# Count matrix of a graph network: groups of three chunks, closed by their own last product, and a run's chunk number and count packed in one word

### Which function is being tuned?

```python
src = randint(200000, 0, 6250)
dst = minimum((6250 * uniform(200000) ** 2.0).astype(int32), 49999)
order = argsort(dst, stable=True); src, dst = src[order], dst[order]
...
h = relu(layernorm(x)); x = x + L0(h, edge_attr_16, src, dst)   # two rounds: segment_sum, then a GRU cell
h = relu(layernorm(x)); x = x + L1(h, edge_index)               # two graph convolutions
h = relu(layernorm(x)); x = x + L2(h, edge_index, edge_attr_16) # mean over the neighbours
h = relu(layernorm(x)); x = x + L3(h, edge_index, edge_attr_32) # an edge network, then a GRU cell
```

### Which lines change?

A group has three chunks instead of two. The first group of a run is split around the further ones: two of its products come first, then the further groups, then its third product, which closes the accumulation; the one-column product with zeros is gone. Operand buffer `i` is therefore released by ScalarE, when it has seen the closed bank, and no longer by TensorE. The operands are laid out chunk by chunk, and each key is stored twice side by side. ScalarE computes the keys of all chunks for the first two tiles, and after that only those of the next tile's range, in blocks of 48 chunks. VectorE loads one word a run and takes it apart into first chunk (low 11 bits) and count with two register operations; TensorE still loads its 16 counts.

```diff
-GW = 2
+GW = 3
+LO_BITS = 11
+LO_BASE = 1 << LO_BITS
...
-        key_pairs = late[:, :].bitcast(f16).rearrange("p (c j) -> p c j", j=GW)
+        keys = late[:, :].bitcast(f16).rearrange("p (c a) -> p c a", a=2)
...
-        oh_lo = [a.bitcast(bf16).rearrange("p (s j) -> p s j", j=GW) for a in lo_words]
+        oh_lo = [scr[:, lo_at + u * GW * P // 2:lo_at + (u + 1) * GW * P // 2].bitcast(bf16).rearrange(
+            "p (j s) -> p j s", j=GW) for u in range(GS)]
...
-        def load_windows(eng, t, first):
+        def load_windows(eng, t, row):
             _, vals = nc.values_load_multi_w_load_instructions(
-                win_tab[0:1, ds(t, 1), first:2, :].rearrange("o t a w -> o (t a w)"), engines=[eng.engine],
...
+                win_tab[0:1, ds(t, 1), row:row + 1, :].rearrange("o t a w -> o (t a w)"), engines=[eng.engine],
...
+        def first_and_more(eng, packed):
+            return [nc.s_assert_within(eng.snap(r), 0, last, ...)
+                    for r, last in ((packed & (LO_BASE - 1), CH - 1), (packed >> LO_BITS, GWMAX - 1))]
...
-            def tile_keys(t, b):
-                act.activation(key_pairs[:, b * CHP:(b + 1) * CHP, 0], lokey, ACT.Identity, bias=neg_base[:, ds(t, 1)])
-                act.activation(key_pairs[:, b * CHP:(b + 1) * CHP - 1, 1], lokey[:, 1:], ACT.Identity,
-                               bias=neg_base[:, ds(t, 1)]).then_inc(s_keys, 1)
+            def tile_keys(before, b):
+                lo, n = load_range(act, before, (6, 7))
+                with act.Fori(0, n) as g:
+                    c = first_chunk(act, lo, g, RBG * 2 * SC, CH - 1)
+                    act.activation(keys[:, ds(c + b * CHP, RBG * 2 * SC), :], bc(lokey[:, ds(c, RBG * 2 * SC)], 2),
+                                   ACT.Identity, bias=neg_base[:, ds(before + 1, 1)])
+                act.drain().then_inc(s_keys, 1)
...
                     act.sem_inc(s_win, -1)
+                    act.sem_inc(s_woh[w % GF], 1)
...
-                        def group(u):
-                            pe.wait_ge(s_wsem, 1)
-                            pe.sem_inc(s_wsem, -1)
-                            for j in range(GW):
-                                m = pe.matmul(bank_w[i][:, 0:WC], oh_lo[u][:, :, j], oh_hi[:, u, j, :],
-                                              start=u < GF and j == 0, stop=False)
-                            m.then_inc(s_woh[u], 1)
-                        group(i)
+                        pe.wait_ge(s_wsem, 1)
+                        pe.sem_inc(s_wsem, -1)
+                        product(i, 0, start=True)
+                        for j in range(1, GW - 1):
+                            product(i, j)
                         with pe.If(more):
                             with pe.Fori(0, more):
                                 for u in (GF, GF + 1) if dense else (rest,):
-                                    group(u)
-                        pe.matmul(bank_w[i][:, 0:1], zrow_h[0:1, 0:P], zrow_h[:, 0:1], start=False,
-                                  stop=True).then_inc(s_win, 1)
+                                    pe.wait_ge(s_wsem, 1)
+                                    pe.sem_inc(s_wsem, -1)
+                                    for j in range(GW):
+                                        m = product(u, j)
+                                    m.then_inc(s_woh[u], 1)
+                        product(i, GW - 1, stop=True).then_inc(s_win, 1)
...
-                for i, rest, k, lo, more in load_windows(v, t, 0):
+                for i, rest, k, packed in load_windows(v, t, 0):
+                    lo, more = first_and_more(v, packed)
...
-                        v.tensor_tensor(oh_lo[u], iota_w[:, k, :, :],
-                                        key_pairs[:, ds(c + b * CHP, 1), :].broadcast_to([P, P, GW]), ALU.is_equal)
-                        v.tensor_tensor(oh_hi_i[:, u, :, :, :],
+                        v.tensor_tensor(oh_lo[u].rearrange("p j (s a) -> p j s a", a=2),
+                                        iota_w[:, k, :, :].unsqueeze(1).broadcast_to([P, GW, P // 2, 2]),
+                                        keys[:, ds(c + b * CHP, GW), :].unsqueeze(2).broadcast_to([P, GW, P // 2, 2]),
+                                        ALU.is_equal)
+                        v.tensor_tensor(oh_hi_i[u],
                                         src_hot[:, ds(c, GW), :].unsqueeze(3).broadcast_to([P, GW, NT, 2]),
                                         dst_word[:, ds(c, GW), :].unsqueeze(2).broadcast_to([P, GW, NT, 2]),
                                         ALU.mult).then_inc(s_wsem, 1)
```

More of the change, by code:

```diff
@@ L72 @@
 GWMAX = -(-(CH + GW) // GW)
+LO_BITS = 11
+LO_BASE = 1 << LO_BITS
+assert CH < LO_BASE
 TC = NT * P
@@ L145, in gnn @@
         dst_i = late[:, CHP:2 * CHP].bitcast(i32)
-        key_pairs = late[:, :].bitcast(f16).rearrange("p (c j) -> p c j", j=GW)
-        tile_tab = sb("tile_tab", [1, NT + 1, 7], i32)
+        keys = late[:, :].bitcast(f16).rearrange("p (c a) -> p c a", a=2)
+        tile_tab = sb("tile_tab", [1, NT + 1, 8], i32)
         win_tab = x_flat[0:1, 0:2 * NW].bitcast(i32).rearrange("o (t a w) -> o t a w", a=2, w=WT)
@@ L209, in gnn @@
         dst_word = build_part(CHB * 2).rearrange("p (c k) -> p c k", k=2)
[L210 to L215, removed]
-        oh_lo = [a.bitcast(bf16).rearrange("p (s j) -> p s j", j=GW) for a in lo_words]
-        iota_w = scr[:, NT * F16 + 2 * NW:NT * F16 + 2 * NW + WT * P * GW // 2].bitcast(f16).rearrange(
-            "p (w s j) -> p w s j", w=WT, j=GW)
+        iota_at = NT * F16 + 2 * NW
+        lo_at = iota_at + WT * P // 2
+        hi_at = lo_at + GS * GW * P // 2
+        HI = GW * WC // 4
+        iota_w = scr[:, iota_at:lo_at].bitcast(f16).rearrange("p (w s a) -> p w s a", w=WT, a=2)
+        oh_lo = [scr[:, lo_at + u * GW * P // 2:lo_at + (u + 1) * GW * P // 2].bitcast(bf16).rearrange(
+            "p (j s) -> p j s", j=GW) for u in range(GS)]
+        hi_words = [stat_w[:, VW + u * HI:VW + (u + 1) * HI] for u in range(GS - 1)] + [scr[:, hi_at:hi_at + HI]]
+        oh_hi_i = [a.bitcast(i32).rearrange("p (j s k) -> p j s k", j=GW, k=2) for a in hi_words]
+        oh_hi = [a.bitcast(f8).rearrange("p (j c) -> p j c", j=GW) for a in hi_words]
         last_rows = scr[:, 0:NT * F16].rearrange("p (t f) -> p t f", f=F16)
@@ L454, in all_visits @@
                         visit(n0 + m, m, *regs)
-        def load_windows(eng, t, first):
+        def load_windows(eng, t, row):
             _, vals = nc.values_load_multi_w_load_instructions(
-                win_tab[0:1, ds(t, 1), first:2, :].rearrange("o t a w -> o (t a w)"), engines=[eng.engine],
[L460 to L464, removed]
+                win_tab[0:1, ds(t, 1), row:row + 1, :].rearrange("o t a w -> o (t a w)"), engines=[eng.engine],
+                min_val=0, max_val=LO_BASE * GWMAX + CH, skip_runtime_bounds_check_because="chunk numbers and counts")
+            return [(k % GF, GF + k % 2, k, v) for k, v in enumerate(vals)]
+        def first_and_more(eng, packed):
+            return [nc.s_assert_within(eng.snap(r), 0, last, skip_runtime_bounds_check_because="the search bounds it")
+                    for r, last in ((packed & (LO_BASE - 1), CH - 1), (packed >> LO_BITS, GWMAX - 1))]
         def load_range(eng, t, which=(0, 1)):
-            lim = [(0, CH - 1), (1, GMAX), (0, NT * GMAX), (1, SMAX), (1, RBMAX), (1, RBG), (0, CH - 1)]
+            lim = [(0, CH - 1), (1, GMAX), (0, NT * GMAX), (1, SMAX), (1, RBMAX), (1, RBG), (0, CH - 1), (1, RBMAX)]
             k0, k1 = which[0], which[-1] + 1
@@ L810, in _, with all_keys @@
             act.preload_act_table(ACT.Copy)
-            def tile_keys(t, b):
-                act.activation(key_pairs[:, b * CHP:(b + 1) * CHP, 0], lokey, ACT.Identity, bias=neg_base[:, ds(t, 1)])
-                act.activation(key_pairs[:, b * CHP:(b + 1) * CHP - 1, 1], lokey[:, 1:], ACT.Identity,
-                               bias=neg_base[:, ds(t, 1)]).then_inc(s_keys, 1)
+            def all_keys(t, b):
+                return act.activation(keys[:, b * CHP:(b + 1) * CHP, :], bc(lokey, 2), ACT.Identity,
+                                      bias=neg_base[:, t:t + 1])
+            def tile_keys(before, b):
[5 more added lines that the diff above has]
+                act.drain().then_inc(s_keys, 1)
             def build_tile(b):
@@ L831, in _ @@
             act.sem_inc(s_build, -1)
-            tile_keys(0, 0)
+            all_keys(0, 0).then_inc(s_keys, 1)
+            all_keys(1, 1)
+            act.drain()
             with act.Fori(0, NT // 2) as i:
-                tile_keys(i * 2 + 1, 1)
+                tile_keys(i * 2, 1)
                 build_tile(0)
-                tile_keys(i * 2 + 2, 0)
+                tile_keys(i * 2 + 1, 0)
                 build_tile(1)
@@ L1140, in build_tile, with product @@
                     for i, rest, _, more in load_windows(pe, t, 1):
```

(29 more changed lines are left out.)

### What did one profiled run look like?

One profiled execution on the slowest core, in us unless ns is written; L12 is line 12 of the kernel. 1 busy time (PEld: TensorE's weight loads), 2 busy tenths in 40 slices (PEclk: granted clock), 3 DMA queues, 4 the chain that ended last, 5 costly groups with the idle time before them and its releaser, 6 DMA issues. The chain is left out here.

```text
span 5318.6 us, 103510 instructions
## 1 busy us (share of the span) xinstructions
PE 3587.5 (67%) x26816; PEld 2610.7 (49%) x26817; DVE 2917.9 (55%) x7720; ACT 1103.0 (21%) x2165; POOL 2092.1 (39%) x2644
## 2 busy tenths in 40 slices
PE   4455177677677598998988984455555566666666
PEld 3444112222222198898988973344344444444455
DVE  5444777666666555342123234555566666666775
ACT  1222113445667601221000110000000000000002
POOL 4555510000000001211111116777777777777771
PEclk6555588888877699999999985555555555555557
DMA  3000000000111153343544432222233333333330
GB/s 131 0 0 0 2 8 25 31 31 37 44 44 50 81 185 115 107 159 134 169 168 159 163 111 67 63 68 68 66 72 70 71 72 73 75 76 73 77 78 22
DMA packets 173664, 404.76 MB, mean 76 GB/s; under 512 B 47902, under 2 KB 109481, under 8 KB 172809
## 3 DMA queue, kind: packets, MB, share of 16 engines
q1 hardware_dynamic: 52409, 259.35, 13.7%
q10 hardware_dynamic: 69360, 91.59, 6.4%
q0 software_dynamic: 51680, 51.82, 5.5%
HBM read 359.52 MB, written 43.07 MB: 76 GB/s over the span
## 5 line engine op out<-in xcount | busy, mean ns | idle before, releaser
L701 POOL DMA_INDIRECT scr<-ptable,src_i x1566 | 1523.4, 973 | 481.5 <-issue 398.3
L670 POOL COPY late<-late 128x256 f32<-128x256 f32 (+1 forms) x65 | 25.8, 398 | 2243.8 <-POOLq L668 2243.8
L1040 PE MATMUL ps_front<-scr,arena 128*128 128x192 bf16 x7203 | 611.8, 247 | 65.9 <-PEq L1038 65.9
L1040 PEld LDWEIGHTS ps_front<-scr,arena 128*128 128x128 fp8e4 x7203 | 600.4, 98 | 75.9 <-issue 73.8
L910 ACT ACTIVATE arena<-arena 128x384 f32<-128x384 f32 x309 | 161.6, 523 | 1860.9 <-ACTq L909 1860.9
L1657 DVE TENSOR_TENSOR stat_w<-arena 128x196 int32 x1350 | 480.3, 356 | 1.2 <-issue 1.2
L962 PE MATMUL ps_front<-arena 128*128 (+1 forms) x930 | 176.5, 362 | 437.8 <-PEq L960 437.8
L962 PE MATMUL ps_back<-arena 128*128 x924 | 175.4, 362 | 398.5 <-PEq L960 398.5
L1148 PE MATMUL ps_front<-stat_w,cand 128*128 128x392 fp8e4 x784 | 242.5, 398 | 296.1 <-PEq L1146 293.8
L1040 PE MATMUL ps_front<-arena 128*128 128x192 bf16 x4802 | 405.6, 247 | 25.3 <-PEq L1038 25.3
L1040 PEld LDWEIGHTS ps_front<-arena 128*128 128x128 fp8e4 x4802 | 399.5, 98 | 29.4 <-issue 27.9
(11 more groups left out here) (374 smaller groups left out, 5805.3 us busy)
## 6 DMA issues: line engine op xcount, KB each, us to landing
arena<-a_dram SPq DMA_DIRECT2D x245, 784.0 KB, 4.3
arena<-low_dram ACTq DMA_DIRECT2D x309, 192.0 KB, 3.3
a_dram<-arena SPq DMA_DIRECT2D x49, 784.0 KB, 3.6
arena<-in_e32g ACTq DMA_DIRECT2D x309, 96.0 KB
scr<-ptable,src_i POOLq DMA_INDIRECT x1566
arena<-in_e16p SPq DMA_DIRECT2D x1, 13387.5 KB, 35.1
x<-in_x_nm SPq DMA_DIRECT2D x1, 1664.0 KB, 8.5
out_nm<-x SPq DMA_DIRECT2D x1, 1664.0 KB
```

The costliest lines, as they stand in the source:

```text
L701: pool.indirect_dma_start(grow[:, g % RING, j, :], None, ptable, bass.IndirectOffsetOnAxis(ap=src_i[:, g * GC + j:g * GC + j + 1], axis=0) ...
L1040: last = pe.matmul(ps_z[b % 2][:, 0:3 * H], amat[b][:, i, :], hsp[k % 2][:, i, :], start=(i == 0), stop=(i == NT - 1))
```

### How fast was the old version?

| | |
|---|---|
| time, median of 3 | 5308.24 us (5307.48 to 5318.42) |
| profiled execution: time | 5320.42 us |
| profiled execution: span | 5318.6 us |
| granted TensorE clock, mean | 0.695 of full speed |
| VectorE busy, share of the span | 2917.9 us, 55% |
| TensorE busy, share of the span | 3587.5 us, 67% |
| count matrix, from 658 us to 1816 us | 1158 us |
| VectorE busy in these four stretches (658, 800, 1100, 1500, 1816) | 100.40 + 205.96 + 256.88 + 194.37 = 757 us |
| granted clock in these stretches | 0.87, 0.88, 0.85, 0.72 |

### Faster or slower?

Faster: a run takes 4.1% less time than it did.

The kernel after the change takes 5090.72 us (median of 8 runs, 5087.44 to 5094.32), the kernel before 5308.9 us beside it: ratio 0.9587, 95% interval 0.9577 to 0.9598, so 218 us less. The forecast was 105 us less.

A forecast was written before the change was run, and what follows sets the result against it. VectorE was taken to pace the count matrix: first groups 713, others 167, tile starts 113 and TensorE stalls about 60 us sum to 1053 against 1158 us, 105 us less. Predicted 5200 us, range 5120 to 5265.

The forecast's parts named there:

- The number of groups: Count matrix: 1350 groups become about 1010, 784 first groups and 230 others, estimated from the square draw of destinations.
- The price of a removed group: Count matrix, VectorE: a group starts every 0.56 us within a run, about 0.74 us where 0.17 us of "issue" comes between.
- First groups: Count matrix, VectorE: 784 x (0.74 + 0.06 + 0.11) = 713 us after the change.
- Stalls on TensorE: Count matrix: VectorE's stalls on TensorE at its low clock take about 60 us after the change.
- Tile starts: Count matrix, VectorE's register loads: with half the registers 49 x 2.3 = 113 us, against about 210 us before.
- Packing as a whole: VectorE's word per run: half the registers at tile starts, two register operations a run, some 0.11 us of them showing.
- Keys and closing product: ScalarE's two key passes, about 2.1 us each a tile, and the 175 ns product: mostly in VectorE's shadow, counted as nothing.
- The strongest way to be slower: VectorE's comparison falls to half rate, about 200 ns more for each of 1010 groups, 5402 us; chance of slower 0.08.

### Why was the prediction wrong?

The direction was right, for the reason given, and the size was half: 218 us less were measured, 105 forecast, and 5090.7 us lies below the range of 5120 to 5265.

**Main cause of the measured outcome.** Groups of three chunks make 1024 groups of 1350: 326 of the 566 further groups vanish, and each had held VectorE for 0.81 us, although its two instructions are busy for only 0.65 us in sum and overlap. That is 254.6 us. The first groups give 106.7 us back, about 36 us of it for the wider instructions and about 70 us for the packed word: with two loaded numbers a run and nothing to take apart, a first group took 0.689 instead of 0.785 us. With groups of two chunks in the otherwise changed kernel the time was 5337.05 us, 246 us more than with three and 0.5% above the kernel before.

**The number of groups: right.** The draw of the destinations gave about 1010 groups, the trace shows 1024; 240 further ones against 230 forecast.

**The price of a removed group: the step that failed.** The prediction took 0.56 us for a further group and 0.74 us for a run's first, because it laid the 0.17 us of "issue" at the start of a new run. It is the other way round: the instruction behind the gap writes to `scr`, which holds the operand buffers of further groups, while first groups write to `cand` and `dif`. A further group behind a first one started 0.83 us after it, a first one behind a further one 0.59 us after it. Entering the loop over further groups costs VectorE's queue two MOVE steps and a register step of 179 ns, where a first group has one of 65 ns. By the trace a further group starts 0.808 us after the group before it and a first group 0.640 us. So the sum for further groups fell by 255 us, not by the 150 us that 566 x 0.56 against 230 x 0.725 gives. This term is about 105 us of the error. Some 7 us of it are waits for TensorE, which the prediction kept apart: further groups waited 25 us for a buffer before and 18 us after. The names of the output tiles stood in the rows that were read.

**First groups: nearly right.** 0.17 us more for each of 784 were forecast, 133 us (0.06 for the width, 0.11 for the register operations); 0.145 us for 735 were measured, 107 us (0.05 and 0.10). The 165 ns that a group's instructions grow were right (167 ns). Undoing the packing alone brought first groups from 0.785 to 0.689 us; with groups of two chunks they took 0.739 us with the packed word and all else of the change, and 0.640 us in the kernel before.

**Stalls on TensorE: too large.** About 60 us were kept for them in the kernel after. For the kernel before the same prices give 784 x 0.74 + 566 x 0.56 + 210 = 1107 us, which leaves 51 us of its 1158. By the semaphores VectorE waited 38 us for an operand buffer before and 20 us after; these waits are part of the 0.808 and 0.640 us above.

**Tile starts: too large a gain.** Halving the registers was to take the 4.3 us of a start to 2.3 us, 97 us in all; 39 us were measured. The load itself halves, 2110 to 1103 ns in the median, but it was only a part of a start, so halving the registers could take about 1 us from it and not 2: behind the branch that closes the loop over two tiles VectorE's queue is empty for 2.8 us in 22 places, 61 us before and 62 us after. The Trainium skill, "Runtime: NRT & Kernel Launch", section "Instruction fetch mechanics", says that a taken branch to a target outside the two pages on hand forces a fetch before execution goes on; the gap stands where that rule puts it, but no run here moved the loop's size, so that it is the fetch isn't shown.

**Packing as a whole: a loss.** The prediction counted about 86 us of cost for the register operations (784 x 0.11) against 97 us of gain at tile starts. In fact packing gives 39 us at the tile starts and costs 89 us at the groups; with two numbers loaded and nothing to take apart the kernel took 5050.11 us, 41 us less than the changed one. VectorE's two instructions over three chunks overlap and need 0.64 us a group; with the two extra steps in its queue it is 0.74 us.

**Keys and closing product: right to count nothing, or nearly.** With the keys of all chunks computed for each tile again, 147 us of ScalarE instead of 20, the kernel took 5093.84 us, the same. In the kernel before 19 us of VectorE's idle time, in three places, ended at ScalarE's keys, so no more than that came from them. With the closing product of zeros put back it took 5101.81 us, 11 us more; VectorE's first groups then waited 13 us for operand buffers instead of 2.

**Left out: the width of a row.** The prediction summed over the count matrix alone. 29 us came ahead of it, from `tile_tab`, the table of each tile's ranges, growing from 7 to 8 words a row: in the kernel before with only that line changed the time fell from 5311.49 to 5279.85 us. VectorE's median load went from 1182 to 590 ns. With 28-byte rows every fourth was fast, that is those that lie a multiple of 16 bytes from the table's start. The Trainium skill, "SBUF — State Buffer", section "Specifications (TRN2)", gives SBUF lines of 16 bytes with a penalty for each new one. The period of four rows agrees with 16 bytes, but the count of lines does not explain it: if the table starts on such a line, VectorE's five words touch two lines in the slow rows as in the fast ones. TensorE's load of one word was not slower (303 against 300 ns in the median). No run here varied the alignment in any other way, so what the extra 0.6 us is stays open.

**The strongest way to be slower did not happen.** The comparison with one more dimension was to fall to half its rate; over 384 columns it takes 358 ns, against 293 ns for 256 before.

**Open.** Behind the count matrix the changed kernel is 16 us shorter; among all the variants this part took between 3489 and 3505 us, and what moves it wasn't tried. In the count matrix of the changed kernel first groups start about 0.3 us late in 83 places though their buffer is free, 25 us in all, nearly always at the same four runs of a tile (the 7th, 8th, 14th and 16th); before the change it was 36 places and 12 us. No run moved these places in the program, and their cause isn't shown.

### What carries over to other kernels?

Where a loop over small groups is paced by one engine, price a removed group by the distance between the starts of its instructions in the timeline, and tell the kinds of group apart by the tile they write before laying a gap at one of them. A register operation in an inner loop is not free once the instructions behind it are short: it is worth weighing a load once a tile (39 us here) against the steps that it saves at each group (89 us). Try rows at multiples of 16 bytes for tables that several registers are loaded from; one unused word a row was worth 32 us here.

### What did the runs show of the hardware?

- A load of 5 registers from SBUF took 1185 ns in three of four rows 28 bytes apart, and 590 ns in each fourth, 112 bytes apart, and in all rows 32 bytes apart (VectorE); on GpSimd 947 and 319 ns for 4 registers from the same rows, on ScalarE 1329 and 754 ns for 6. One register on TensorE took 303 and 300 ns.
- Loads from the table of runs took 1103 ns for 16 registers and 2110 ns for 32 in the median, a difference of 63 ns for each further register. VectorE needed 1.8 to 2.3 us for 16, and 2.8 to 3.4 us for 32, in every second tile, just behind the gap at the loop's branch.
- Of VectorE's two instructions in a group the second starts 0.27 us after the first, though the first lasts 0.36 us, and the next first one 0.37 us after a second that lasts 0.46 us, if its queue is ready by then. So a pair that is 0.82 us busy has a pace of 0.64 us, and that is where 0.1 us of register operations shows.
- The granted TensorE clock in the count matrix was 0.82 before, with TensorE 829 us busy in 1158, 0.88 after, 711 us in 971, and 0.91 with the closing product back, 777 us in 977.
- VectorE's queue took 77 ns from one register operation to the step behind it, though each is shown with 45 ns.
